# A gated-attention layer with a mixture-of-experts layer: Silu from the activation table, a narrower bias window, and copies moved between engines

### What is the reference?

```python
# attention, x is [8, 512, 128]; uv_w is [640, 128]
xn = x / max(rms(x), 1e-5) * g
uv = silu(xn @ uv_w.T);  u, v, base = uv[..., :256], uv[..., 256:512], uv[..., 512:]
base = rope(base[:, :, None, :] * gamma + beta);  q, k = base[:, :, 0], base[:, :, 1]
idx = arange(512)[None, :] - arange(512)[:, None] + 511     # of the key minus of the query
kernel = square(relu((q @ k.T + w_rel[idx]) / sqrt(128)))   # w_rel has 255 entries
out = x * res_scale + (u * (kernel @ v)) @ o_w.T
# experts, x is the sum of the above and its input, layer-normed
probs = softmax(xn @ Wr + br);  scores, idx = top_k(probs, 2)
full_e = relu(xn @ W1_e + b1_e) @ W2_e + b2_e
output = sum_k scores_k * (full_idx_k - c_idx_k + c_total)
```

### What does the change do?

- `silu` moves to ScalarE: one activation with the function Silu from PSUM to the result, for base, u and v. VectorE's product is gone, and the factors 1/2 and 1/4 go from the scale of the base and from `x1`. The router's exponential is made from tanh(x/2) by (1 + t) / (1 - t): Tanh on ScalarE and three small VectorE instructions more.
- The sine product reads the scaled base in one half of the partitions and writes the other half, in two instructions of 64 partitions; the swap copies are gone. The sine table is loaded with its halves exchanged, in two transfers.
- The bias matrix has the last entry of w_rel subtracted and is 256 columns wide instead of 896. The last entry is added as the bias of Relu, per partition; it is loaded once, to all partitions. Score tiles 0 and 1 add a window of 256 and 128 columns, tiles 2 and 3 none.
- `x1` is written straight into `acc`. ScalarE's scaling of `acc` in place happens in the expert blocks, one tile of 128 tokens in every second block from block 4 on.
- The second copy of the rows is a DMA from SP's queue, SBUF to SBUF (`copy_rows` is SP's now); that of the last batch stands ahead of the load of block 18. In the blocks, `RES_AT` is 4.
- ScalarE's and VectorE's orders in a stage change: the base of `n` gets its Silu at the end of the stage, `first_norm` comes earlier, the gate stands ahead of the softmax, the positions ahead of the statistics.

```diff
-            nc.scalar.activation(xnT[:, 0:1], ones[:, 0:1], ACT.Tanh).then_inc(s_act0, 1)
+            nc.scalar.activation(xnT[:, 0:1], ones[:, 0:1], ACT.Silu).then_inc(s_act0, 1)
...
+            def silu(b, n, q):
                 act.wait_ge(proj_ps, 3 * b + n + 1)
+                if n == 0:
+                    after(act, scaled, 2 * b)
+                if n == 1:
+                    after(act, gated, b - 1)
+                if n == 2:
+                    after(act, av_ps, b - 1)
+                o, ps = ((base2[:, :], B_xT), (u2[:, q % 2, :], B_uv),
+                         (v2[:, q % 2, :, :].rearrange("p t e -> p (t e)"), B_uv))[n]
+                nc.scalar.activation(o, ps[:, :], ACT.Silu).then_inc(silu_done, 1)
...
-                nc.scalar.activation(ex[:, :, :], lm[:, :, :], ACT.Exp).then_inc(exp_done, 1)
+                nc.scalar.activation(th[:, :, :], lm[:, :, :], ACT.Tanh, scale=0.5).then_inc(exp_done, 1)
...
-                nc.scalar.activation(s_rel[:, j % 2, :], B_S[:, j % 2, :], ACT.Relu).then_inc(k_step, 1)
+                nc.scalar.activation(s_rel[:, j % 2, :], B_S[:, j % 2, :], ACT.Relu, bias=w_last[:, :]).then_inc(k_step, 1)
...
+            def residual_of_ffn(i):
+                act.wait_ge(sc2_ready, i // T + 1)
+                act.wait_ge(xs2_ready, i // T + 1)
+                nc.scalar.activation(acc[:, i, :], acc[:, i, :], ACT.Identity, bias=mr2[:, i:i + 1],
+                                     scale=sc2[:, i:i + 1]).then_inc(acc_ready, 1)
...
             for n, p, a, r, q in pipeline(act):
                 if p is not None:
-                    tanh(p, 0)
-                if a is not None:
-                    squares(a, 0)
-                    squares(a, 1)
-                if p is not None:
                     scale_base(p)
                 if a is not None:
-                    squares(a, 2)
-                    squares(a, 3)
+                    for j in range(T):
+                        squares(a, j)
                 if p is not None and a is None:
                     act.wait_ge(s_ld_skew, 32)
                 if p is not None:
-                    tanh(p, 1)
-                    swap_base(p, 0, HALF)
-                    swap_base(p, HALF, 0)
+                    silu(p, 1, q + 1)
...
-                if r is not None:
-                    evac_xnT(r)
                 if n is not None:
                     scaled_x(n)
                 if r is not None:
-                    residual_of_ffn(r)
+                    evac_xnT(r)
+                if n is not None and a is not None:
+                    first_norm(n, q)
...
                 if r is not None:
                     exps(r)
-                    copy_rows(r, q + 1)
+                if n is not None and a is None:
+                    first_norm(n, q)
                 if p is not None:
-                    tanh(p, 2)
+                    silu(p, 2, q + 1)
                 if n is not None:
-                    first_norm(n, q)
+                    silu(n, 0, q)
...
+                if n % 2 == 0 and RES_AT <= n < RES_AT + 2 * NT:
+                    residual_of_ffn((n - RES_AT) // 2)
...
+            def copy_rows(b):
+                sp.wait_ge(xs2_ready, b + 1)
+                after(sp, scattered[b % 2], 16 * TOPK * T * (b // 2))
+                sp.dma_start(rows[:, b % 2, 1, :, 0:D], rows[:, b % 2, 0, :, 0:D]).then_inc(xn_copied[b % 2], 16)
+            for b in range(BATCH - 1):
+                copy_rows(b)
...
+                if n == NSLOT + 2:
+                    copy_rows(BATCH - 1)
...
-            sp.dma_start(sinT[:, :], rope_sin).then_inc(s_ld_rope, 16)
+            for lo, hi in ((0, HALF), (HALF, 0)):
+                sp.dma_start(sinT[lo:lo + HALF, :], rope_sin[hi:hi + HALF, :]).then_inc(s_ld_rope, 16)
...
+                act.dma_start(w_last[:, :], w_rel[0, NREL - 1:NREL].partition_broadcast(P)).then_inc(s_ld_last, 16)
...
-                for s in range(7):
-                    d = 6 - s
+                for s in range(2):
+                    d = 1 - s
...
-                    nc.tensor.matmul(B_S[:, j % 2, :], qk[:, 1, j * P:(j + 1) * P], qk[:, 0, :],
-                                     start=True, stop=False)
-                    for part in range(2):
-                        last = nc.tensor.matmul(B_S[:, j % 2, :], ident_r[:, :], G[:, part, (3 - j) * P:(3 - j) * P + L],
-                                                start=False, stop=(part == 1))
+                    varies = (2 - j) * P
+                    last = nc.tensor.matmul(B_S[:, j % 2, :], qk[:, 1, j * P:(j + 1) * P], qk[:, 0, :],
+                                            start=True, stop=True)
+                    if varies > 0:
+                        for part in range(2):
+                            last = nc.tensor.matmul(B_S[:, j % 2, L - varies:], ident_r[:, :], G[:, part, 0:varies],
+                                                    start=False, stop=(part == 1), skip_group_check=True)
...
-                tt(t2[:, :, :], gswap[:, :, :], sinT[:, :].unsqueeze(1).broadcast_to(both),
-                   ALU.mult).then_inc(rope_step, 1)
+                for lo, hi in ((0, HALF), (HALF, 0)):
+                    tt(t2[lo:lo + HALF, :, :], gbase[hi:hi + HALF, :, :],
+                       sinT[hi:hi + HALF, :].unsqueeze(1).broadcast_to([HALF, 2, L]), ALU.mult).then_inc(rope_step, 1)
...
+                link(ts(em[:, :, :], th[:, :, :], -1.0, 1.0, ALU.mult, ALU.add))
+                link(nc.vector.reciprocal(em[:, :, :], em[:, :, :]))
+                link(stt(ex[:, :, :], th[:, :, :], 1.0, em[:, :, :], ALU.add, ALU.mult))
```

More of the change, by code:

```diff
@@ L32 @@
 EPS = 1e-5
[L34 removed]
+POOL0, ROPE, SOFT, TOP, POS = 22, 4, 10, 3, 6
 TABA, TAIL_AT, TABB = 16, 2, 21
@@ L161, in build_layer @@
         lm = sb("lm", [P, T, NE + TOPK])
+        th = sb("th", [P, T, NE + TOPK])
+        em = sb("em", [P, T, NE + TOPK])
         ex = sb("ex", [P, T, NE + TOPK])
@@ L215, in build_layer @@
         fin += [w.rearrange("p k l -> p (k l)").rearrange("p (t k d) -> p t k d", t=T, k=TOPK)
-                for w in (gbase[:, :, :], gswap[:, :, :])]
+                for w in (gbase[:, :, :], th_v[:, :].rearrange("p (k l) -> p k l", k=2))]
         fin += [v2[:, q, :, :].rearrange("p t (k d) -> p t k d", k=TOPK) for q in range(2)]
@@ L498, in _ @@
             act.dma_start(ow_raw[:, :], o_w).then_inc(s_ld_uvw, 16)
+            with nc.allow_non_contiguous_dma(reason="one word for all partitions, once"):
+                act.dma_start(w_last[:, :], w_rel[0, NREL - 1:NREL].partition_broadcast(P)).then_inc(s_ld_last, 16)
             with nc.allow_non_contiguous_dma(reason="512 words, once"):
@@ L516, in evac_xT @@
                 nc.scalar.activation(xT[:, q % 2, 0, :], B_xT[:, :], ACT.Copy).then_inc(xT_ready, 1)
-            def tanh(b, n):
-                th, ps = ((th_b, B_xT), (th_u, B_uv), (th_v, B_uv))[n]
+            def silu(b, n, q):
                 act.wait_ge(proj_ps, 3 * b + n + 1)
-                after(act, silu_done, 3 * b + n - 2)
-                nc.scalar.activation(th[:, :], ps[:, :], ACT.Tanh, scale=0.5).then_inc(tanh_done, 1)
+                if n == 0:
[7 more added lines that the diff above has]
+                nc.scalar.activation(o, ps[:, :], ACT.Silu).then_inc(silu_done, 1)
             def evac_xnT(b):
@@ L561, in squares @@
                 after(act, k_step, 8 * b + 2 * j - 2)
-                nc.scalar.activation(s_rel[:, j % 2, :], B_S[:, j % 2, :], ACT.Relu).then_inc(k_step, 1)
+                after(act, s_ld_last, 0 if b else 16)
+                nc.scalar.activation(s_rel[:, j % 2, :], B_S[:, j % 2, :], ACT.Relu, bias=w_last[:, :]).then_inc(k_step, 1)
                 if j == 0:
@@ L568, in scale_base @@
             def scale_base(b):
-                act.wait_ge(s_gh, 1)
+                after(act, s_ld_small, 0 if b else 16 * 4)
                 act.wait_ge(silu_done, 3 * b + 1)
@@ L591, in evac_d @@
                                      ACT.Copy).then_inc(s_d, 1)
-            def copy_rows(b, q):
-                act.wait_ge(xs2_ready, b + 1)
-                nc.scalar.activation(rows[:, q % 2, 1, :, 0:D], rows[:, q % 2, 0, :, 0:D], ACT.Copy).then_inc(xn_copied, 1)
             def weights_of(n):
@@ L1058, in ln2_stats @@
                 dve.wait_ge(res_step, 2 * b + 2)
-                after(dve, acc_ready, b)
-                stt(x1[:, :, :], B_o[:, 0:T * D].rearrange("p (t d) -> p t d", t=T), 1.0 / (4 * S), res[:, :, :],
+                x1 = acc[:, tok(b), :]
+                stt(x1, B_o[:, 0:T * D].rearrange("p (t d) -> p t d", t=T), 1.0 / S, res[:, :, :],
                     ALU.mult, ALU.add).then_inc(x1_ready, 1)
@@ L1064, in ln2_stats @@
                 for t in range(T):
-                    last = nc.vector.bn_stats(st2[:, t, :], x1[:, t, :])
+                    last = nc.vector.bn_stats(st2[:, t, :], acc[:, b * T + t, :])
                 link(last)
@@ L1077, in ln2_apply @@
```

(23 more changed lines are left out.)

78 lines of the change are left out of this document (26 added, 52 removed).

### What did one profiled run look like?

How to read it: one execution, slowest core, us unless ns; L and a number is a source line. 1 busy time by engine, 2 the same in 40 slices (tenths; PEclk the granted TensorE clock), 3 DMA queues, 4 the chain that set the end, 5 groups by cost and what they waited for, 6 DMA issues and landing times.

```text
span 346.6 us, 7624 instructions
## 1 busy us (share of the span) xinstructions
PE 312.5 (90%) x2032; PEld 253.1 (73%) x2032; DVE 237.7 (69%) x744; ACT 239.2 (69%) x466; POOL 187.2 (54%) x191
## 2 busy tenths in 40 slices
PE   1279999999999999999999899999999999999940
PEld 1167647675765757566575799999999999999930
DVE  1578557878887787878878866895455555547743
ACT  1365857969879697887846487677777777777710
POOL 7141303316857666674737277677775454555550
PEclk9999999999999999999999999999999999999995
DMA  6982200000101001010101342333433222239518
GB/s 163 315 302 74 63 0 2 0 0 9 57 0 39 26 23 38 2 55 8 41 23 55 77 95 72 101 83 105 110 102 95 77 70 72 59 68 334 178 42 242
DMA packets 33403, 28.39 MB, mean 82 GB/s; under 512 B 5401, under 2 KB 28868, under 8 KB 33364
## 3 DMA queue, kind: packets, MB, share of 16 engines
q1 hardware_dynamic: 25634, 16.43, 17.3%
q0 software_dynamic: 4320, 8.47, 7.3%
q10 hardware_dynamic: 3410, 3.03, 3.2%
HBM read 16.75 MB, written 11.61 MB: 82 GB/s over the span
## 4 chain that ended last, share of the span: by engine, by line
PE 49%; DVE 14%; ACT 12%; issue 11%; POOL 11%; DMA 2%; POOLq 0%; ACTq 0%; DVEq 0%; SPq 0%
PE B_uv L844 17%; PE B_o L855 17%; POOL slots L454 5%; PE B_o L794 3%; ACT xs L538 2%; PE B_m L718 2%; ACT gswap L580 2%; ACT acc L538 2%; ACT s_rel L562 2%; PE B_o L785 2%; POOL rs L445 1%; DVE go L1052 1%; PE B_S L769 1%; ACT gbase L574 1%; ACT th_u L523 1%
## 5 line engine op out<-in xcount | busy, mean ns | idle before, releaser
L484 POOL DMA_INDIRECT y<-u,xb x71 | 70.4, 992 | 45.5 <-ACT u L616 35.1
L855 PE MATMUL B_o<-W2s,K 128*128 x568 | 75.2, 275 | 0.8 <-DVE K L1233 0.8
L454 POOL DMA_INDIRECT slots<-rows,pos x64 | 64.7, 1010 | 18.6 <-issue 18.3
L855 PEld LDWEIGHTS B_o<-W2s,K 128*128 128x128 f32 x568 | 69.0, 192 | 1.2 <-issue 1.2
L785 PE MATMUL B_o<-K,v 128*128 128x512 f32 x128 | 59.5, 597 | 0.0
L605 ACT ACTIVATE t<-W1s 128x644 f32 x36 | 26.6, 739 | 19.9 <-DVE yd L1239 19.9
L844 PE MATMUL B_uv<-xbT,t 128*128 128x128 f32 x288 | 38.2, 276 | 0.3 <-ACT xbT L611 0.3
L1233 DVE TENSOR_TENSOR K<-B_uv,t 128x512 f32<-128x512 f32 x36 | 24.9, 691 | 18.0 <-PE B_uv L844 17.5
L785 PEld LDWEIGHTS B_o<-K,v 128*128 128x128 f32 x128 | 22.8, 190 | 19.5 <-issue 17.7
L844 PEld LDWEIGHTS B_uv<-xbT,t 128*128 128x128 f32 x288 | 35.1, 192 | 0.4 <-issue 0.4
L773 PE MATMUL B_S<-G,ident_r 128*128 128x512 f32 x64 | 32.9, 594 | 0.0
(11 more groups left out here) (202 smaller groups left out, 651.3 us busy)
## 6 DMA issues: line engine op xcount, KB each, us to landing
xb<-slots SPq DMA_DIRECT2D x71, 65.0 KB, 1.9
x_all<-L_attn_x SPq DMA_DIRECT2D x8, 256.0 KB, 3.0
W1s<-L_ffn_W SPq DMA_DIRECT2D x1, 2048.0 KB, 11.3
x_all<-y SPq DMA_DIRECT2D x4, 512.0 KB, 6.4
out<-acc SPq DMA_DIRECT2D x6, 256.0 KB
y<-u,xb POOLq DMA_INDIRECT x71, 2.3
slots<-rows,pos POOLq DMA_INDIRECT x64, 2.5
slots<-zrow SPq DMA_DIRECT2D x9, 65.0 KB, 2.9
```

The lines of the kernel that those rows point to most:

```text
L454: pool.indirect_dma_start(out=slots, out_offset=bass.IndirectOffsetOnAxis(ap=pos[:, q % 2, c:c + 1], axis=0), in_=rows[:, q % 2, c // T, c ...
L484: pool.indirect_dma_start(out=y2, out_offset=bass.IndirectOffsetOnAxis(ap=xb[:, k, D:D + 1].bitcast(u32), axis=0), in_=yb[:, k, :], in_off ...
L855: last = nc.tensor.matmul(B_y[n % 2], hT[:, n % 2, c * P:(c + 1) * P], W2s[:, bass.ds(w + c * D, D)], start=(c == 0), stop=(c == T - 1))
```

### How fast was the old version?

| | us |
|---|---|
| median of 3 runs | 348.5 (348.23 to 348.53) |
| profiled execution, its own time | 348.46 |
| its span in the profile | 346.6 |
| TensorE busy | 312.5 (90% of the span) |
| ScalarE busy | 239.2 (69%) |
| VectorE busy | 237.7 (69%) |
| GpSimd busy | 187.2 (54%) |

### What was predicted before the run?

TensorE was taken to bound the attention stages, ScalarE and VectorE close. Start -2.2, first stage 0, five stages -7.9, last-but-one -1.3, last -0.4, blocks +0.1: -11.7 from 348.46, so 336.8 us, range 333.5 to 342.

### What happened to the run time?

Run time went down by 3.6%.

The changed kernel takes 335.84 us, median of 4 runs (335.47 to 336.34), against 348.51 (348.23 to 349.01): a ratio of 0.9636 [0.9619, 0.9653], 12.7 us less. The prediction was 336.8, with 333.5 to 342. The profiled execution took 335.92, its span 334.1 (346.6 before).

What follows compares the result with a forecast made beforehand.

Steps and rivals of the forecast that it cites:

- TensorE bounds the stages, and the other two run close behind: Attention stages: TensorE stays the bound, ScalarE and VectorE close to it; 78%, 333.5 to 340 us.
- The rival by the load-weights share: Attention stages: load share 13.27 of 20.60 us, so not TensorE's; bound passes to VectorE, 342 us, 12%.
- The five stages: Five full attention stages between score starts: 102.9 us becomes 5 x 19.0 = 95.0, so -7.9.
- ScalarE 13 us of 19: ScalarE's work in an attention stage: 17.25 - 4.7 + 0.4 = 13 us in a stage of 19.
- the rival: Stages: Silu and Tanh need different tables, two loads per stage, 1 us in all; 338 us, 4%.
- 1.6 in all: VectorE in a stage: 0.5 us spare up to the logits, 1.1 after; softmax and positions end at 18.3, delaying nothing.
- Start: Up to the first scores: TensorE's second projection starts at 21.85 in place of 24.08, -2.2, bounds 0 and 3.0.
- One of the signs: Sign that the forecast is right: the base scaling is done before the scores begin.
- First stage: First attention stage: base not early, score buffers free 1.2 us late, eating the gain: 0, bounds -1.4 and +0.5.
- Last stage -0.4: Last stage: VectorE's table work sets the time; ScalarE's 0.61 us copy ahead of the first block's input goes, 0.4 counts.
- Blocks: Expert blocks: 32 acc scalings of 0.482 fit ScalarE's 0.52 us waits, 0 to 0.1; rival that they pay: 352, 3%.
- Row copy: SP's eight 256 KB transfers: some 15 us hide them, price 0; without cover, scatters late, 2 us each time.

Runs made afterwards that it cites:

- relu_first_z: Changed kernel with ScalarE's first two Relus ahead of their Squares and GpSimd's product z x res_scale made by VectorE: 333.54 us, ratio 0.9569.
- exp_router: Changed kernel with the router's exponential made by Exp on ScalarE again, without the three small VectorE steps from Tanh: 336.12 us, ratio 0.9641.
- z_on_vector: Changed kernel with GpSimd's product z x res_scale of batches 0 to 6 made by VectorE, ahead of x1: 335.87 us, ratio 0.9642.
- extra_product: Changed kernel with one more VectorE product (1.22 us, result unused) before the router's logits in the first seven stages: 340.71 us, ratio 0.9776.
- best: Changed kernel with Relus first, z product on VectorE, first stage's base scaling behind the second Square, and VectorE's last stage reordered: 331.67 us, ratio 0.9516.
- before_narrow: Kernel before the change with only the narrow bias windows, the last entry added as Relu's bias: 353.25 us, ratio 1.0112.
- acc_in_stages: Changed kernel with the acc scaling of batches 0 to 6 back in ScalarE's stages, only the last batch's in the blocks: 338.75 us, ratio 0.9722.
- start_tanh: Changed kernel with only the first sequence's u made as before, Tanh on ScalarE and product on VectorE: 342.08 us, ratio 0.9802.

### Why was the prediction right, point by point?

- *TensorE bounds the stages, and the other two run close behind*: right. 18.59 of 18.73 busy, and taking 0.27 of its waiting away shortens the stage by that (relu_first_z). "A change pays only if it takes work from TensorE and makes the other two no later" has its proof in the pair: the windows alone +4.8, the rest alone -6.2, together -12.7. So the windows cost time by themselves, most of it by the lower clock, and give 6.3 on top of the rest. No run separates, within the rest, what Silu, the dropped swaps and the row copy by SP are each worth in a stage. The rival by the load-weights share falls: it is 12.06 of 18.73, and TensorE's score work still set the stage.
- *The five stages*, forecast -7.9, measured -9.25: right in its working, with its size off by 0.27 a stage. The score work fell by 1.4 as said (four passes cost 0.39 together, not 0.47), and the fourth tile does wait for the second Relu, some 0.4 and not 0.3. But the gaps of before were larger than read. I took one, 0.46, from the earlier trace rows. By the starts the router and the transposition gave back 0.60, and the output 0.22 in its wait for the gate. Sum: -1.0 - 0.6 - 0.2 = -1.8, of -1.85 measured. The total came within 1 us also because this miss and the smaller ones at the start, in the last stage and in the blocks go opposite ways.
- *ScalarE 13 us of 19*: 13.46 of 18.73. Silu 1.02 and 0.59, Relu 0.674: as priced. One table load: right, and in exp_router two of 1.28 a stage, beside three VectorE steps less, cost nothing that can be measured (0.3), where the rival had 1.
- *VectorE has "1.6 in all" to spare, and what follows the gate ends at 18.3, "so they delay nothing"*: this step failed. Its sum is off too: the 11.1 us up to the logits have GpSimd's hold in them, and the 0.5 takes it off again, so 1.1 was spare there by its own numbers (1.29 in the stage that did not start late). The gate ends at 16.1, as said. The sine halves cost 1.220 each, as priced. What was missed is GpSimd's product, which starts when the scatters end. Before, it ran beside VectorE's product for v; now it meets softmax and positions and holds one of them for 1.4 to 1.7. The second missed piece is the reciprocal over 40 elements, 0.40 and not 0.2. So in three of the stages softmax and positions end up to 1.5 us behind the output, 20.2 us into the stage in place of 18.3, x1 is late, and VectorE's wait for the router behind it is 0 to 0.3 us in place of 1.29. It cost nothing (z_on_vector takes the hold away, and the time stays), as VectorE took up the delay in that wait; extra_product shows that it could not have taken up 1.22 more in every stage. That it fitted is close to luck: the delay of up to 1.5 us is about as long as that wait, and the prediction had none of it.
- *Start*: -2.0 for -2.2, u's Silu from 21.00 and not some 0.2 sooner, since the u projection ended at 20.7. One of the signs did not come: the base scaling ends 0.2 us behind the first score (90.83), which costs nothing, as the first Relu waits 1.07 for that score. *First stage*: 0 said, -0.2.
- *Last stage -0.4*: wrong, -0.1. ScalarE's copy did go from ahead of block 0's input, but that input now waits 1.12 us for the DMA of its rows; the next wait behind it, 1.09 for block 1's Relu, grew by 0.3. VectorE's table work sets the time there, as said, and best shows it: with another order 1.6 us went.
- *Blocks*: right, 0 for 28 scalings by experiment. *Row copy*: right; the copies land in 3.3 us (DMA issues: count, size, us to landing), and GpSimd's list of waits has no scatter that waits for one.

```profile
rows<-rows SPq DMA_DIRECT2D x8, 256.0 KB, 3.3
```

### What carries over to other kernels?

Where three engines run close together, shortening the work of one alone buys waits, and waits can be dearer than the work (here by the clock that fell behind them): price the part with its neighbours as they are, and then with the neighbours relieved. Count the gaps of a stage by the starts on both sides of each wait, not by the one wait that a row names, and look into a busy time that is longer than its count of instructions explains. When an instruction is moved, ask what the other engines do at its new time: a small one can be held for as long as a neighbour's large one.

### What did the runs show of the hardware?

- A VectorE instruction of 0.2 us took 1.6 to 1.9 while GpSimd's 1.28 us product on SBUF ran, and 0.2 once that product was gone (z_on_vector). The Trainium skill (Trainium Architecture — The Big Picture, What this means for kernel authors) says that VectorE and GpSimd share a port pair in SBUF under an exclusive lock; the trace agrees, 1.90 where 0.17 is usual. A larger VectorE product that reads PSUM was not held at such a time: the one for v in the kernel before took 1.22 from 114.68, with GpSimd's product from 114.62.
- TensorE's granted clock was 0.50 (1.2 GHz) for over 3 us at a time in four kernels (before_narrow, acc_in_stages, extra_product, start_tanh), each time behind waits; where the starts tell its cost, it is 1.0 to 1.6 us. A wait of 1.89 us at the start of the kernel before, behind fourteen narrow passes, did not bring it; one of 2.08 at the same place in before_narrow, behind four, did.
- Sine halves that read 64 partitions and write the other 64 take 1.220 us, what all 128 partitions take: the crossing is free, the halving gains nothing.
